# Causal attention beside a gated network: Q and K copied first in each step, small score units first, a denominator bias given to ScalarE

### What does this kernel compute?

```python
q, k, v = split_heads(x @ Wq.T), split_heads(x @ Wk.T), split_heads(x @ Wv.T)
sim = jnp.where(causal_mask, neg, jnp.einsum('bhid,bhjd->bhij', q, k) / math.sqrt(hd))
exp_sim = jnp.exp(sim - jnp.max(sim, axis=-1, keepdims=True))
denom = jnp.sum(exp_sim, axis=-1, keepdims=True) + jnp.exp(denom_bias)   # one bias a head
out = jnp.einsum('bhij,bhjd->bhid', exp_sim / denom, v)
s = out.transpose(0, 2, 1, 3).reshape(b, n, d) @ Wo.T + bo
x = x + s * g          # g: the gate from the coupling network
```

### What does the change do?

Five edits, all in block 1's attention but for a load:

1. `UNITS` is (3,0), (2,1), (7), (6), (5), (4). The places of the `values` portions in the step stay.
2. ACT copies Q and K (`take_qk`) ahead of the exponentials of unit 0, not behind them.
3. The bias is added by ACT while it copies the sums: `keep_sums` is two instructions of 256 columns in place of one of 512, the second an Identity with a bias for each row. DVE's `invert` has three parts, not four. For this `ebias` is one column of 128 rows (one load of SP in place of four).
4. `invert` stands behind units 2, 3 and 4, not 0 to 3.
5. POOL's `finish` (sequence n-3) stands ahead of `scale` (sequence n-2).

```diff
-N_SECOND = 26
+N_SECOND = 23
-    UNITS = ((5,), (3, 0), (6,), (2, 1), (4,), (7,))
+    UNITS = ((3, 0), (2, 1), (7,), (6,), (5,), (4,))
-        ebias = sb("ebias", [P, HG])
+        ebias = sb("ebias", [P, 1])
...
-            ] + [(ebias[32 * h:32 * h + 32, :], bias[h:h + 1, :].broadcast_to([32, HG])) for h in range(HG)]
+                (ebias[:, :], col(d["bias_rows"])),
+            ]
...                                                     # POOL, attend
+                if age == 3:
+                    finish(n - 3, 1 - par)
                 if age >= 2:
                     scale(n - 2, par)
-                if age == 3:
-                    finish(n - 3, 1 - par)
...                                                     # ACT, keep_sums
-                    act.activation(OS[:, par, :], psO[:, :], ACT.Copy).then_inc(A.sums_kept, 1)
+                    act.activation(OS[:, par, 0:S], psO[:, 0:S], ACT.Copy)
+                    act.activation(OS[:, par, S:2 * S], psO[:, S:2 * S], ACT.Identity, bias=ebias[:, 0:1]).then_inc(A.sums_kept, 1)
...                                                     # ACT, step
-                        probs(n, par, u)
                         if u == 0 and left:
                             take_qk(n + 1, 1 - par)
+                        probs(n, par, u)
+                act.wait_ge(bias_made, 1)
                 each_late(act, step)
...                                                     # DVE, invert
-                    done = 3 * n + part
+                    done = 2 * n + part
-                        dve.tensor_tensor(RC[:, :, :], den, ebias[:, :].unsqueeze(1).broadcast_to([P, JB, HG]), ALU.add
-                                          ).then_inc(A.divided, 1)
+                        dve.reciprocal(RC[:, :, :], den).then_inc(A.divided, 1)
                     if part == 2:
-                        dve.wait_ge(A.divided, done)
-                        dve.reciprocal(RC[:, :, :], RC[:, :, :]).then_inc(A.divided, 1)
-                    if part == 3:
...                                                     # DVE, step
-                        if u < 4 and age >= 2:
-                            invert(n - 2, par, u)
+                        if u in (2, 3, 4) and age >= 2:
+                            invert(n - 2, par, u - 2)
...
-            dve.wait_ge(bias_made, 1)
             causal()
```

More of the change, by code:

```diff
@@ L414, in _ @@
             sp.wait_ge(net_zeroed, 2)
-            bias = d["bias_by_head"]
             second = [
@@ L1368, in step @@
                             turn(n, par, u)
-                        for part in range(4):
+                        for part in range(3):
                             invert(n - 1, 1 - par, part)
-                        for part in range(4):
+                        for part in range(3):
                             invert(n, par, part)
@@ L1490, in host_arrays @@
     a["L0_ffn_W2"] = np.ascontiguousarray(w2.transpose(1, 0, 2))
-    a["bias_by_head"] = np.ascontiguousarray(np.ascontiguousarray(inputs["L1_attn_denom_bias"]).reshape(HG, HG))
+    a["bias_rows"] = np.repeat(np.ascontiguousarray(inputs["L1_attn_denom_bias"]).reshape(HEADS), HD)
     a["consts"] = constants()
```

### What does the profiler show before the change?

One profiled execution on the slowest core, in us unless ns is written; L12 is line 12 of the kernel. 1 busy time (PEld: TensorE's weight loads), 2 busy tenths in 40 slices (PEclk: granted clock), 3 DMA queues, 4 the chain that ended last, 5 costly groups with the idle time before them and its releaser, 6 DMA issues.

```text
span 645.6 us, 19858 instructions
## 1 busy us (share of the span) xinstructions
PE 510.4 (79%) x8000; PEld 348.6 (54%) x8000; DVE 445.4 (69%) x870; ACT 427.9 (66%) x1202; POOL 211.3 (33%) x242
## 2 busy tenths in 40 slices
PE   3969875888988788851489997688899888999862
PEld 3947664676776577641322224455665555565541
DVE  6688995121121389977857887589988999988980
ACT  3569982334234589942457777788888888888850
POOL 5237700000000277916700000323444335454323
PEclk9989996799999989996579998799999999999987
DMA  9411120033232122000064520000000000000000
GB/s 280 127 55 53 54 84 3 0 107 121 75 101 72 40 55 55 11 1 1 1 136 92 110 54 1 2 3 2 12 10 9 16 8 8 8 8 15 12 10 24
DMA packets 27467, 29.64 MB, mean 46 GB/s; under 512 B 4881, under 2 KB 19218, under 8 KB 27410
## 3 DMA queue, kind: packets, MB, share of 16 engines
q1 hardware_dynamic: 25362, 24.64, 14.3%
q0 software_dynamic: 2048, 4.20, 2.3%
HBM read 12.84 MB, written 9.70 MB: 35 GB/s over the span
## 4 chain that ended last, share of the span: by engine, by line
PE 54%; DVE 23%; ACT 10%; issue 9%; POOL 2%; DMA 1%; DVEq 0%; ACTq 0%; POOLq 0%
PE ps L800 11%; PE ps L869 7%; PE ps L777 7%; PE ps L893 4%; DVE BIG L1333 4%; PE ps L861 4%; DVE MX L1322 4%; PE ps L698 3%; ACT BIG L1102 3%; DVE BIG L1288 2%; PE ps L706 2%; DVE MX L1273 2%; PE ps L651 2%; PE ps L903 2%; PE ps L907 2%
## 5 line engine op out<-in xcount | busy, mean ns | idle before, releaser
L1322 DVE TENSOR_REDUCE MX<-ps 128x4 f32<-128x768 f32 (+7 forms) x128 | 92.1, 740 | 31.3 <-PE ps L783 31.3
L1042 ACT ACTIVATE PRS<-ps,MX 128x128 f32<-128x128 f32 (+5 forms) x384 | 102.2, 398 | 11.9 <-DVE MX L1322 11.1
L777 PE MATMUL ps<-kz,qy 64*128 64x320 f32 (+7 forms) x512 | 87.6, 450 | 8.7 <-ACT XNS L1042 4.8
L515 POOL DMA_INDIRECT BIG<-y_rows,SLOT x32 | 30.3, 946 | 147.3 <-DMA y_rows<-GATES 137.8
L548 POOL TENSOR_TENSOR kz<-qkT,cf 128x512 f32<-128x512 f32 x16 | 16.6, 1039 | 168.5 <-ACT qkT L1031 168.5
L1102 ACT ACTIVATE BIG<-ps,b 128x336 f32<-128x336 f32 x64 | 33.2, 540 | 56.8 <-PE ps L861 54.9
L1389 DVE TENSOR_TENSOR GATES<-ps,b 112x384 f32<-112x384 f32 x16 | 8.9, 558 | 83.8 <-PE ps L869 83.8
L800 PE MATMUL ps<-BIG,Vbd 128*32 128x256 f32 (+7 forms) x1024 | 55.5, 295 | 9.0 <-DVE BIG L1333 8.1
L1042 ACT ACTIVATE XNS<-ps,MX 128x224 f32<-128x224 f32 (+1 forms) x128 | 48.5, 463 | 21.0 <-DVE MX L1322 21.0
L777 PEld LDWEIGHTS ps<-kz,qy 64*128 64x128 f32 x512 | 41.2, 189 | 29.8 <-issue 20.4
L1333 DVE STREAM_TRANSPOSE BIG<-PRS 128x768 f32<-128x768 f32 (+2 forms) x96 | 57.1, 621 | 0.0
(11 more groups left out here) (159 smaller groups left out, 1140.8 us busy)
## 6 DMA issues: line engine op xcount, KB each, us to landing
BIG<-BIG SPq DMA_DIRECT2D x48, 128.0 KB, 2.3
BIG<-in_L_ffn_W_dram SPq DMA_DIRECT2D x16, 256.0 KB, 3.7
xin_rows<-zeros SPq DMA_DIRECT2D x1, 2688.0 KB
BIG<-xin_rows SPq DMA_DIRECT2D x8, 336.0 KB, 4.8
y_rows<-GATES SPq DMA_DIRECT2D x8, 336.0 KB, 2.9
X<-in_L_attn_x_dram SPq DMA_DIRECT2D x4, 512.0 KB, 6.1
out_dram<-OB SPq DMA_DIRECT2D x16, 128.0 KB, 1.8
b<-in_L_ffn_b_dram SPq DMA_DIRECT2D x1, 512.0 KB, 4.8
```

The lines of the kernel that those rows point to most:

```text
L515: pool.indirect_dma_start(G[:, t, :], None, y_rows, bass.IndirectOffsetOnAxis(SLOT[:, t:t + 1], 0)).then_inc(gathered[c], 16)
L777: pe.matmul(both, q, kz[r:r + 64, par, :, 0:kn], start=(at == 0), stop=False, skip_group_check=True, tile_position=(r, 0))
L1042: last = act.activation(PR1[slot][:, to:to + kn], PS[slot][:, i, src:src + kn], ACT.Exp, bias=MX1[:, slot, j, i, g:g + 1])
L1322: a = dve.tensor_reduce(MX1[:, slot, j, :, :], PS[slot][:, :, at:at + 2 * kn].rearrange("p i (g k) -> p i g k", g=2), AX.X, ALU.max, negat ...
```

### How fast was the old version?

| | us |
|---|---|
| median of 3 runs | 652.04 (650.26 to 652.96) |
| the profiled execution | 647.44, of which its span 645.6 |
| busy PE, DVE, ACT, POOL | 510.4, 445.4, 427.9, 211.3 |
| span from the first Q and K of block 1 on PE to the end | from 400.14 to 645.6 |

### Faster or slower?

Change in run time: -2.5%.

The changed kernel takes 634.69 us (median of 4 runs, 630.94 to 635.96), the kernel before 651.15 us (4 runs, 646.0 to 652.96). The ratio is 0.975, with a 95% interval of 0.971 to 0.979. The forecast of 638.7 us was 4 us too high; the range of 633.5 to 647 holds the time.

What follows compares the result with a forecast made beforehand. Two level rings, PE with DVE and PE with ACT, were taken to bound the step. Fourteen steps gave -12.7 us, the start +0.5, the end -0.7 and -0.4: -13.3, from 652.04 to 638.7 us, range 633.5 to 647.

Steps and rivals of the forecast that it cites:

- Two level rings: Block 1's attention steps: PE with DVE, 13.64 us, and PE with ACT, level; shortening one alone gives next to nothing.
- the second ring: PE and ACT, last unit's maxima through the Q and K copy to the projection: 5.98 us, 4.3 after the change.
- DVE's path: DVE from the last unit's maxima to its transposition: 5.03 us in place of 5.93, the step 12.73.
- The bias: ACT adds it while copying the sums: +0.2 us a step on ACT, 0 in the steps.
- The start: Step 0, exponentials behind the Q and K copy and the table load: +0.5 us, bounds 0 and 1.9.
- the shorter last unit gives some of it back at the first `values`: Step 0: part of a +0.7 us delay on ACT is regained by the first `values`, so +0.5 was taken.
- The +0.7 ahead of it: Step 0: ACT's delay in us, with copy 0.48 and table load 1.28 first and unit (5)'s 1.38 still owed.
- The end: Step 15: -0.7 us on DVE up to the last `values`, and -0.4 for a clock that may stay up.
- The ring through the spread of V: Rival at 12.3 us a turn takes over; if its waits leave steps of 13.2, 645 us; chance 0.20.
- PE was not the bound: Rival that PE becomes the bound: steps of 12.1 to 12.3 us, 631.5 us in all; chance 0.10.
- The floor of 12.1: PE's busy us a step in the kernel before, taken as the least a step could be.
- The copy at the head of ACT's queue: Rival that exponentials wait behind the Q and K copy every step: slower, 656 us with 1.9; chance 0.05.

Runs made afterwards that it cites:

- e1: Kernel before with the new order of units alone: steps of 13.41 us, 640.93 us in all.
- e2: Kernel before with ACT's copy of Q and K ahead of unit 0's exponentials alone: steps of 13.66 us, 646.84 us in all.
- e3: Kernel before with the new order of units and the copy of Q and K first: steps of 13.17 us, 641.11 us in all.
- e4: Changed kernel with the three parts of the inversion behind units 0, 1 and 2 again: steps of 13.10 us, 639.82 us in all.
- e5: Changed kernel but DVE adds the bias, with four inversion parts behind units 1 to 4 and four small loads: steps of 12.77 us, 633.85 us in all.
- e6: Changed kernel with POOL's scale ahead of its finish, as before: steps of 12.77 us, 631.23 us in all.
- e8: Changed kernel with DVE's transposition of the last unit ahead of the next sequence's unit 1 maxima: steps of 12.15 us, 625.07 us in all.
- e7: Changed kernel with one extra one-column exponential on ACT that brings the table load forward: steps of 12.79 us, 635.6 us in all.
- e11: Changed kernel with table load early, last transposition ahead of unit 1's maxima, Q and K made behind unit 1's scores, and another unit order: 619.27 us.

### Why was the prediction right, and where it missed?

**Two level rings.** Shown. Removing either alone gave 0.25 (e1) and 0 (e2) a step, both together 0.56 in the first six steps of e3 and 0.49 on average. The place of the second ring was wrong: it was drawn from the last unit's maxima, and in e1 it goes from the maxima of (5) through the spread of V. This did not touch the sum, since the copy goes first in the changed kernel, but the expectation for e1, 13.6, was 0.2 off.

**DVE's path.** Foretold 5.03, measured 5.15; the step 12.73, measured 12.77. Of the 0.89 that a step lost, 0.33 is the inversion's first part (e4 against the changed kernel). The other 0.56 is the units with the copy, as the first six steps of e3 have it. In the changed kernel the bias and POOL's order have none of it (e5, e6). That DVE's path set the step is shown by e8, where the wait went with it.

**The bias.** Foretold 0 in the steps, and 0 it is, but only because the inversion moved as well. The prediction took the addition to be 0.49 us outside the ring. That row holds 0.17 of work and a wait for POOL (last section), and at its old place beside the new units the addition takes up to 1.68 and costs some: from e3 to e4, which lacks it, the step goes from 13.17 to 13.10, and from 13.23 to 13.10 in the last eight. POOL's order differs between those two as well; e6 shows nothing for that order, though in the changed kernel only.

**The start.** Foretold +0.5, measured +1.55. The step of the prediction that failed is "the shorter last unit gives some of it back at the first `values`". The +0.7 ahead of it was right for the old units: e2, which has them with the copy first, shows +0.70. With the new units nothing comes back. The first `values` wait for Q and K of sequence 2, and these for the spread of V of sequence 1, which stands on ACT behind the exponentials of the first five units. A shorter last unit leaves more work in those five: they take 7.32 us (408.43 to 415.75), in e2 7.02 (408.61 to 415.63). PE's timeline, first in the kernel before:

```profile
419.70 1.10 PE L751 MATMUL ps<-xT,w_qkv 128*128 128x256 f32 x4 [1.42 <-ACT Vbd L1053]
```

then in the changed kernel:

```profile
417.41 1.44 PE L751 MATMUL ps<-xT,w_qkv 128*128 128x256 f32 x4 [1.50 <-ACT Vbd L1053]
418.78 1.44 PE L777 MATMUL ps<-kz,qy 64*128 64x192 f32 x8
```

and in e7:

```profile
419.98 1.10 PE L751 MATMUL ps<-xT,w_qkv 128*128 128x256 f32 x4 [1.96 <-ACT Vbd L1053]
421.01 1.11 PE L777 MATMUL ps<-kz,qy 64*128 64x192 f32 x8
```

Counted from the first Q and K of the block, this Q and K starts at 19.56 before, at 20.55 in the changed kernel and at 19.72 in e7. So 0.99 of the 1.55 is ACT's delay, and e7 shows that the table load makes 0.83 of that. The other 0.56 is the clock: from there to the first `values` it is 4.09 before, 4.65 in the changed kernel and 4.10 in e7, and the granted clock in the changed kernel is 0.51 from 418 to 420 us, where it was 1.00 before. In e7 it is 0.50 too, but later, from 422 to 424. The prediction had no term for this.

**The end.** The path to the last `values` was foretold -0.7 and measured -0.69. Behind it, -0.4 was foretold and -1.60 measured: in this execution the clock stayed up. It is no sure gain. Here is the PE timeline of e7, whose instructions there are the changed kernel's, with the same idle times (in the changed kernel they are 1.10 at 608.98 and 1.80 at 611.49):

```profile
611.32 0.71 PE L812 MATMUL ps<-w_out,oT 128*128 128x128 f32 x4 [1.10 <-POOL oT L558]
613.83 1.08 PE L800 MATMUL ps<-BIG,Vbd 128*32 128x256 f32 x8 [1.80 <-DVE BIG L1336]
```

Eight matmuls take 1.08 there and 0.64 in the changed kernel. From the last `values` to the end it was 17.61 and 17.60 us (changed, e6), 19.35 (e5) and 20.37 (e7), where the kernel before has 19.21; in the other kernels it was 19.0 to 20.6. So the term should have had a spread of some 3 us, from -1.6 to +1.2, and the profile has the lucky side.

**Ahead of the attention.** The profiled execution came to block 1's first Q and K 3.28 us sooner, which no step foretold. Over 13 profiled executions this point lies between 396.86 and 400.26. Its mean is 398.3 for the five kernels with four small loads of the bias and 398.6 for the eight with one, so the loads do not make it; the two profiles shown happen to lie at or near its ends. That leaves about 13 us for the change, 1.2 of them luck at the end. The medians are 16.5 apart, and the interval, 0.971 to 0.979, is 14 to 19 us. Where the other 3 us or so lie, no run shows: the kernel before has one profile, and its median moved by 3.6 us from one group of runs to another.

**The rivals.** The ring through the spread of V did not take over in the changed kernel: PE waits 0.35 for it in a step, but DVE's path is longer. It holds the step in e8, at 12.17, and in the last steps of e3. PE was not the bound; it is idle for 0.85 to 0.93 a step. The floor of 12.1 given for that rival was too high, as e11 has steps of 11.82. The copy at the head of ACT's queue waited for Q and K at the start, and in the loop it follows the sums without idle time.

### What carries over to other kernels?

A wait that is seen in every step is worth what the second longest ring allows: find that ring, and price the two together, before removing it. In a ring, only what stands between the two ends of one engine's path counts, so move short work out of the path; taking the addition off DVE, which was busy for 89% of a step, gave nothing once the addition stood where POOL was idle. A short last unit helped while DVE's path from its maxima set the step; in e11, where PE does, the order with a longer one is the fastest. Before moving an instruction ahead of an engine's first use of a function, look for the table load that stays behind.

### What did the runs show of the hardware?

The addition of 32 columns that the change took from DVE has no fixed length. DVE's timeline in e3 and POOL's:

```profile
515.42 1.68 DVE L1346 TENSOR_TENSOR RC<-DT,ebias 128x32 f32<-128x32 f32 x1
```

```profile
515.16 1.90 POOL L550 TENSOR_TENSOR qy<-qkT,cf 128x1024 f32<-128x1024 f32 x1
```

It ends at 517.10, POOL's instruction at 517.06. In e5 it stands where POOL is idle, and its median is 0.17; in the kernel before 0.49, in e1 0.98, in e2 1.11, in e3 1.59, for the same instruction. In the loop of these four it ends 0.04 to 0.05 us after the end of an instruction of POOL, L548 in the kernel before and e1, L550 in e2 and e3. So up to 1.5 us of DVE's time are spent waiting for POOL when the two meet. The Trainium skill ("SBUF — State Buffer", *SBUF: two separate sides*) says that a DVE instruction with two inputs in SBUF and a POOL instruction that reads SBUF lock a port pair against one another for a whole instruction; the trace agrees. The reciprocal, which has one input, does not wait: in e4 it took 0.31 (at 516.40) beside the same instruction of POOL (515.62, 1.90 long), and 0.30 in e3, where POOL is idle.

The granted clock fell for some us in places where another execution of the same instructions kept it: at the end and at the start (above), and in one step of e2, 15.26 us in place of 13.63. No run here shows what decides it.
